# Gathers that wait for the expert groups of their own tile, in a decoder layer with a mixture of experts

## The edit

Each tile's first gather now waits for the number of stored groups that can hold its rows: the 20 static ones and 4 overflow groups for each tile of the half so far. Before, the first gather of a half waited for all 36 groups of the half. The tables of step times are made anew, with a start for each tile instead of one period, and with the normalising and finishing of the tail placed for each half.

```diff
+PAGES_A_TILE = EXTRA // PER_HALF
...
-PERIOD = 50.40
+TILE_FROM = (-4.37, 46.73, 98.75, 149.69, 201.51, 252.40, 303.71, 355.43)
 STEP_AT = {
-    "qkv0": -19.93, "qr0": -16.37, "qkv1": -12.15, "qr1": -11.31, "rope0a": -10.44, "rope0b": -10.26,
...
+    "qkv0": -32.33, "qr0": -31.70, "qkv1": -30.53, "qr1": -27.29, "qkv2": -23.81, "qr2": -21.52,
...
-E_FROM = (341.86, 556.18)
-E_PACE = (5.489, 7.264)
+E_FROM = (311.34, 634.74)
+E_PACE = (7.407, 12.833)
...
-TAIL_FROM = (639.17, 944.06)
-TAIL_PACE = (13.477, 16.246)
-NORM_AFTER, FINISH_AFTER = 0.01, 6.74
+TAIL_FROM = (580.90, 1014.15)
+TAIL_PACE = (25.774, 27.370)
+NORM_AFTER = (60.05, 36.01)
+FINISH_AFTER = (72.94, 49.69)
...
-            todo = [(t * PERIOD + at, 0, t, s) for s, at in STEP_AT.items() for t in range(TILES)]
+            todo = [(TILE_FROM[t] + at, 0, t, s) for s, at in STEP_AT.items() for t in range(TILES)]
...
                 t, b = divmod(i, BT)
+                if b == 0:
+                    stored = GROUPS * h + STATIC + PAGES_A_TILE // BLK * (t % PER_HALF + 1)
+                    for p in range(2):
+                        pool.wait_ge(y_stored[p], 16 * (stored // 2))
                 if i % (4 * PER_HALF) == 0:
                     pool.wait_ge(prow_ready, h + 1)
-                    for p in range(2):
-                        pool.wait_ge(y_stored[p], 16 * (GROUPS // 2) * (h + 1))
```

More of the change, by code:

```diff
@@ L44 @@
 FILLS = (PAGES - 1) // FILL
-PERIOD = 50.40
+TILE_FROM = (-4.37, 46.73, 98.75, 149.69, 201.51, 252.40, 303.71, 355.43)
 STEP_AT = {
[11 rows of a table removed]
[L59 to L62, removed]
[11 rows of a table added]
+    "th1": 88.33, "top": 88.60, "rep": 88.68, "sh": 88.94, "idx": 90.69, "pick": 90.73,
+    "shs": 91.08, "shy": 92.07, "xs": 93.91, "tot": 94.60, "cnt": 95.06, "page": 98.32,
+    "pl1": 101.77, "rk2": 105.10, "pl2": 109.28, "pos": 113.44, "pat": 113.85, "wt": 126.89,
+    "pw": 133.18,
 }
@@ L69 @@
 HEADS = ("hd00", "hd01", "hd10", "hd11")
-E_FROM = (341.86, 556.18)
-E_PACE = (5.489, 7.264)
+E_FROM = (311.34, 634.74)
+E_PACE = (7.407, 12.833)
 SUB_AT = (
-    {"tr0": 1.23, "tr1": 1.51, "xt0": 2.52, "xt1": 2.73, "dn0": 3.49, "dn1": 3.77, "y0": 5.17, "gt": 5.60, "y1": 5.99, "si": 7.56},
-    {"tr0": 0.94, "tr1": 2.88, "dn0": 3.66, "xt0": 3.90, "xt1": 4.62, "y0": 4.89, "dn1": 4.94, "gt": 5.86, "y1": 7.99, "si": 8.53},
+    {"tr0": -0.01, "tr1": 1.14, "xt0": 2.57, "xt1": 2.90, "dn0": 4.37, "dn1": 4.77, "y0": 5.33, "gt": 6.47, "y1": 7.63, "si": 7.91},
+    {"tr0": 10.84, "tr1": 11.05, "dn0": 14.60, "xt0": 15.15, "dn1": 15.21, "xt1": 16.51, "y0": 18.62, "gt": 19.17, "y1": 20.89, "si": 27.14},
 )
 NEXT = (("y0", "dn0", "dn1", "y1"), ("y0", "dn0", "dn1", "y1"))
-TAIL_FROM = (639.17, 944.06)
-TAIL_PACE = (13.477, 16.246)
-NORM_AFTER, FINISH_AFTER = 0.01, 6.74
+TAIL_FROM = (580.90, 1014.15)
+TAIL_PACE = (25.774, 27.370)
+NORM_AFTER = (60.05, 36.01)
+FINISH_AFTER = (72.94, 49.69)
 FIRST = (("ident", P), ("cols", 4), ("wo", P), ("center", P), ("wqkv", 3 * P))
@@ L261, in events @@
                     if i % BT == BT - 1:
-                        todo += [(now + NORM_AFTER, 2, i // BT, "norm"), (now + FINISH_AFTER, 2, i // BT, "finish")]
+                        todo += [(now + NORM_AFTER[h], 2, i // BT, "norm"), (now + FINISH_AFTER[h], 2, i // BT, "finish")]
             return sorted(todo)
```

## The computation

```python
x = _layernorm(x + _L0_attn_ref(x, ...))          # linear attention, 16 heads, no softmax
x = _layernorm(x + _L0_xattn_ref(x, ctx_1024, ...))   # a scan over the 128 positions
x = _layernorm(x + _L0_ffn_ref(x, ...))
# _L0_ffn_ref, NUM_EXPERTS = 160, TOP_K = 8, INTER = 64
probs = jax.nn.sigmoid(x @ router_w.T + expert_bias[None, :])
top_w, top_idx = jax.lax.top_k(probs, TOP_K)
top_w = top_w / (jnp.sum(top_w, axis=-1, keepdims=True) + 1e-09) * ROUTED_SCALE
combine = combine.at[jnp.arange(T)[:, None], top_idx].set(top_w)
h1w = jax.nn.silu(jnp.einsum('th,eih->eti', x, w_gate)) * combine.T[:, :, None]
routed = jnp.einsum('eti,ehi->th', h1w, w_down)
shared = jax.nn.silu(x @ w_gate_shared.T) @ w_down_shared.T
```

## The kernel as it stood

| what | value |
|---|---|
| time, median of 3 runs (lowest, highest) | 1013.37 us (1008.99, 1018.28) |
| the profiled execution's own time | 1020.46 us |
| its span | 1018.6 us |
| TensorE busy | 589.3 us (58%) |
| VectorE busy | 555.2 us (55%) |
| GpSimd busy | 522.0 us (51%) |
| ScalarE busy | 300.3 us (29%) |
| HBM over the span | 199 GB/s |

### Profiler output for the unedited kernel

How to read it: one execution, slowest core, us unless ns; L and a number is a source line. 1 busy time by engine, 2 the same in 40 slices (tenths; PEclk the granted TensorE clock), 3 DMA queues, 4 the chain that set the end, 5 groups by cost and what they waited for, 6 DMA issues and landing times.

```text
span 1018.6 us, 17720 instructions
## 1 busy us (share of the span) xinstructions
PE 589.3 (58%) x6338; PEld 442.5 (43%) x6338; DVE 555.2 (55%) x1800; ACT 300.3 (29%) x649; POOL 522.0 (51%) x530
## 2 busy tenths in 40 slices
PE   3757668495757759699695757757676760000000
PEld 1435445263534437567575646646565650000000
DVE  5155787838788887766662301213765474334243
ACT  2123233313332233643642334423343230000000
POOL 5000067471756657371563700273777656777773
PEclk9985959557685959799897678877998785555555
DMA  8996044110202231486788986999999962222221
GB/s 339 423 414 283 10 148 154 58 53 9 81 32 73 83 116 54 157 287 217 277 280 259 312 278 188 354 255 417 401 342 329 343 208 77 52 62 62 54 62 39
DMA packets 74892, 194.55 MB, mean 191 GB/s; under 512 B 14954, under 2 KB 35636, under 8 KB 71732
## 3 DMA queue, kind: packets, MB, share of 16 engines
q1 hardware_dynamic: 46900, 119.97, 34.0%
q0 software_dynamic: 16384, 33.59, 10.8%
q10 hardware_dynamic: 11520, 39.85, 10.2%
HBM read 108.32 MB, written 94.37 MB: 199 GB/s over the span
## 4 chain that ended last, share of the span: by engine, by line
PE 33%; DVE 19%; DMA 12%; POOL 12%; issue 10%; SPq 8%; ACT 5%; ACTq 0%; POOLq 0%; DVEq 0%
POOL energy L417 6%; SPq L336 6%; POOL q_head L417 6%; PE ps_e L906 4%; PE ps_f L974 4%; PE ps_e L1080 3%; DMA prods<-y_e 3%; DMA w_ring<-in_w_st 3%; PE ps_f L996 3%; DMA w_ring<-in_w_dyn 2%; PE ps_e L1110 2%; PE ps_f L1080 2%; PE ps_b L1040 2%; DVE nt L613 2%; PE ps_b L906 2%
## 5 line engine op out<-in xcount | busy, mean ns | idle before, releaser
L398 POOL DMA_INDIRECT rows<-x,pos_all x256 | 257.9, 1007 | 251.6 <-DVE pos_all L796 176.0
L417 POOL DMA_INDIRECT energy<-prods,prow x128 | 121.8, 951 | 133.1 <-issue 104.8
L417 POOL DMA_INDIRECT q_head<-prods,prow x128 | 121.5, 950 | 41.0 <-issue 38.9
L906 PE MATMUL ps_e<-first_s,x_ring 128*128 128x128 f32 x464 | 77.0, 318 | 49.6 <-DMA w_ring<-in_w_dyn 25.3
L848 DVE COPY y_e<-ps_e 128x512 f32<-128x512 f32 x36 | 24.9, 690 | 119.7 <-PE ps_e L1080 110.4
L906 PEld LDWEIGHTS ps_e<-first_s,x_ring 128*128 128x128 f32 x464 | 61.3, 164 | 63.5 <-DMA w_ring<-in_w_dyn 28.3
L1110 PE MATMUL ps_e<-xT_e,w_ring 128*64 128x128 f32 x928 | 75.0, 312 | 19.1 <-issue 18.4
L550 ACT ACTIVATE xT_e<-ps_e 128x512 f32<-128x512 f32 x108 | 61.6, 597 | 62.0 <-PE ps_e L906 61.4
L1110 PEld LDWEIGHTS ps_e<-xT_e,w_ring 128*64 128x64 f32 x928 | 59.5, 157 | 28.7 <-issue 23.4
L670 DVE TENSOR_TENSOR energy<-ps_f,later_s 128x512 f32<-128x512 f32 x64 | 41.3, 686 | 52.7 <-PE ps_f L974 52.7
L569 ACT ACTIVATE pre<-mix,shift,nt 128x128 f32<-128x128 f32 x32 | 13.2, 481 | 177.3 <-DVE shift L629 177.3
(11 more groups left out here) (185 smaller groups left out, 1217.5 us busy)
## 6 DMA issues: line engine op xcount, KB each, us to landing
rows<-x_ring SPq DMA_DIRECT2D x24, 1536.0 KB, 20.4
prods<-y_e ACTq DMA_DIRECT2D x72, 512.0 KB
x_ring<-rows SPq DMA_DIRECT2D x58, 512.0 KB
w_ring<-in_w_dyn SPq DMA_DIRECT2D x208, 96.0 KB
w_ring<-in_w_st SPq DMA_DIRECT2D x32, 512.0 KB
v_head<-in_w_dyn SPq DMA_DIRECT2D x48, 96.0 KB
rows<-x,pos_all POOLq DMA_INDIRECT x256
v_head<-in_w_st SPq DMA_DIRECT2D x8, 512.0 KB
```

What stands on the lines that cost most here:

```text
L398: pool.indirect_dma_start(out=rows[t // PER_HALF][:, :], out_offset=bass.IndirectOffsetOnAxis(ap=pos_all[:, t, b, k:k + 1], axis=0), in_=x ...
L417: pool.indirect_dma_start(out=pick_at(i)[:, k].bitcast(I32), out_offset=None, in_=prods[h][:, :], in_offset=bass.IndirectOffsetOnAxis(ap=p ...
L906: return pe.transpose(dst, src, ident_s)
```

## Measured

Faster: a run takes 7.4% less time than it did.

The changed kernel takes 939.31 us (median of 4 runs, 929.82 to 942.29) against 1011.85 us for the kernel before on the same chip. The ratio is 0.9259, with a 95% interval of 0.9176 to 0.9341: about 72 us less. The profiled execution took 942.29 us with a span of 940.5 us. The work is the same: GpSimd was busy for 524.2 us (522.0 before), VectorE for 555.2 us in both.

What follows compares the result with a forecast made beforehand. GpSimd's gathers were taken to bound the end: start at 785 to 795, 160 for gathers, 13 for the finish, about 963 against 1018.6 us. On the median that is 958 us, 925 to 995 in 8 of 10 cases.

Steps and rivals of the forecast that it cites:

- GpSimd bounds the end: 160 us of gathers and 13 us behind them: After the last expert product copy only the second half's 128 gathers remain, 1.25 us each, then 13 us of finish.
- The start, put at 785 to 795 us: Tile 4's gathers start after 24 of the second half's 36 groups instead of all; the twenty-fourth lands near 785 us.
- this may add to the gain: The earlier expert start in the new order may add to the gain; no size given.
- the last dozen groups lie denser: The second half's copies run from 655.7 to 841.0, 5.3 us a group, the last dozen a little denser.
- Tiles 5 to 7: Tile 5's 28 groups are there before GpSimd comes to it; the same holds for tiles 6 and 7.
- GpSimd must be free by then, and the first half's cut wait frees it: First half's gathers, waiting for 24 groups, may start some 40 us or more earlier and be through before 785.
- Gathers beside full DMA queues take some time back: DMA queues, already full at 750 to 800, may take some gain back by gathers beside weight loads; no size given.
- The other side: a new order that delays the attention tiles: Attention tiles 7 us later each, second half's stores end some 60 us later, about 1025 us; slower by over 1%: 0.06.

## Looking back

### Why the prediction was right, and what it left out

The kernel was forecast at 958 us (925 to 995) and took 939.31 us. The forecast gain was about 55 us, the measured one about 72.

The main cause is the one forecast: the last 128 gathers of GpSimd, those of the second half of the tokens, 160 us long at 1.25 us each, start before the last of the half's 36 expert groups is stored, at 766.93 us instead of 845.11 us. With the new waits, VectorE's sums of the gathered rows moved to fit them, and every attention and expert step in its old order, the kernel took 963.49 us against 1019.15 us; with the second half's old wait put back into the changed kernel, and that half's sums placed after the last group, it took 982.45 us instead of 939.31. The earlier experts of the new order give the rest, 2.0%.

That the time lies near the forecast rests in part on luck: the prediction priced the cut waits alone, and with these alone, in the old tables, the kernel took 1003.54 us.

- **GpSimd bounds the end: 160 us of gathers and 13 us behind them.** Right. In the changed kernel the second half's gathers run from 766.93 to 927.8, and the span ends 12.7 us later. The gathers did not speed up or slow down; only their start moved.
- **The start, put at 785 to 795 us.** The start is the landing of the second half's 24th group. This term was mis-sized: 766.93. It was read from the old schedule, in which the 24th group's store, issued at 777.66, lands near 784 us (an estimate from the 6.5 us that the same step took in the changed kernel). In the changed kernel that store is issued 17 us earlier, at 760.46; with the new waits and the attention and expert steps in their old order it was issued at 782.15, so the new order is what brings it forward. The prediction said that this may add to the gain and gave it no size. Its remark that the last dozen groups lie denser does not hold either: the stores of the first 24 and of the last 12 both come 5.3 us apart in the kernel before. The new step order with the old waits took 996.22 us, 2.0% less than before (1.2 to 2.9%), which is the part that was left out of the sum. Which of the moved steps does it was not separated. Tiles 5 to 7, which need 28, 32 and 36 groups, never waited, as forecast: behind the first of the 128 gathers GpSimd is idle for no more than 0.31 us at a time.
- **GpSimd must be free by then, and the first half's cut wait frees it.** Right. The size given, some 40 us or more earlier, would by itself have ended them only near 791 us and not before 785, but the first half's gathers start at 575.14 us instead of 655.38, 80 us earlier, and are through at 752.3. It was needed, too: with that wait put back, and the sums moved to later groups, GpSimd reached the second half's gathers at 791.73 us, straight behind the first half's, and the kernel took 968.30 us.
- **That nothing but the waits for stored groups and GpSimd's own queue holds a gather.** This step, taken without a word, failed, and the changed tables hid it. A gather also needs a free buffer, which VectorE gives by a sum, and the place of that sum is fixed in VectorE's order. With the new waits and the old tables the kernel took 1003.54 us (984.26 to 1024.52): in its trace the gathers started at 590.71 us, stood still for 78.57 us behind the first sum, and the 224 that were left ran from 709.03 us to the end. The trace of the kernel before showed this wait already, behind its first 32 gathers:

```profile
708.90 0.94 POOL L417 DMA_INDIRECT energy<-prods,prow  x1 [13.83 <-DVE mix L865]
```

An earlier start of the first half could not move this gather, as long as the first sum kept its place: it came at 708.90 us with the old waits and at 709.03 us with the new ones. The prediction spoke of the new tables only as something that moves the attention and the experts; their move of the sums is what makes the cut waits pay.
- **Gathers beside full DMA queues take some time back.** Not shown. ScalarE's copies of the second half's products are spread over 175.8 us in the changed kernel and over 185.3 us in the kernel before. With the second half's gathers held back to the end they took 170.6 us, and with both old waits in the new order 175.7 us, by one trace each. They took longer, 194.6 us, only with the first half's old wait put back; there VectorE also stood some 24 us waiting for gathers ahead of its sums, so full DMA queues are not shown to be the reason.
- **The other side: a new order that delays the attention tiles.** The opposite happened: the new order with the old waits took 996.22 us, less than before.

The Trainium skill, page "Perfetto Trace Analysis", section "DMA Instruction — SWDGE (GPSIMD)", says that the profile's end of such an instruction is the end of writing its descriptors, not of moving the data. The trace agrees, as VectorE's timeline of the changed kernel shows at the end (start, length, instruction, then the idle time ahead of it and what ended it):

```profile
929.26 0.35 DVE L869 SCALAR_TENSOR_TENSOR mix<-q_head,w_all,xs_all 128x128 f32<-128x128 f32 x1 [7.01 <-DMA q_head<-prods,prow]
929.65 2.68 DVE L869 SCALAR_TENSOR_TENSOR mix<-q_head,w_all,mix 128x128 f32<-128x128 f32 x7
```

The last gather's row on GpSimd ends at 927.76, and the sum that needs its data starts 1.5 us later, released by the DMA. So the 12.7 us after the queue are the last landing, one sum (about 3 us), the norm and the store.

### What to carry to other kernels

When a chain ends in one engine's own queue, ask for each of its waits what the first item really needs, and move the queue's start, not its length. A wait that is cut is worth only the distance to the next thing that holds the same queue: here a buffer that another engine frees, at a place fixed in that engine's order, and the items of the same queue ahead of it. So cut waits and the order of the consumers together, and price them in pairs: the second half's wait was worth some 43 us and the first half's some 26 us where the other was already cut, while the two and the sums that go with them gave about 55. And before you cut a wait, look in the old trace for the next one on the same queue: here a wait of 13.83 us behind the first sum, which grew to 78.57 us when the wait ahead of it was cut alone.

### What the runs showed of the hardware that was not expected

The gathers of 128 rows kept their pace whatever the DMA engines did: one in 1.25 us (0.94 us and a gap of 0.30) in the stretch with a DMA share of 1.04 (40 in 50 us, 37.87 us busy) and in the tail with a share of 0.20 (40 in 50 us, 38.07 us busy) alike.

Between two kernels with the same order of work in the first 550 us (the changed one and that with the second half's old wait) the first product copy came at 363.7 and 348.4 us. TensorE's granted clock differed (columns: window, length in us, busy time and number of instructions of TensorE, weight loads, VectorE, ScalarE and GpSimd, mean granted clock as a share of full speed, DMA share, GB/s; the changed kernel first):

```profile
0.00:100.00 100.00, 69.44 (x618) 40.43 (x619) 47.03 (x127) 27.45 (x73) 14.51 (x13) 1.00 0.92 373
100.00:200.00 100.00, 80.42 (x740) 53.49 (x742) 80.72 (x281) 32.43 (x82) 44.45 (x42) 0.64 0.25 91
```

```profile
0.00:100.00 100.00, 66.93 (x627) 38.63 (x628) 48.83 (x133) 28.09 (x75) 14.51 (x13) 0.90 0.92 373
100.00:200.00 100.00, 78.83 (x856) 51.19 (x856) 84.02 (x301) 34.40 (x88) 52.67 (x50) 0.73 0.27 96
```

The run with full speed in the first 100 us had 0.64 in the next and got fewer instructions done there (740 matmuls against 856, 281 instructions of VectorE against 301). Two more kernels with this order, the one with both old waits and the one with the first half's old wait, had 1.00 in the first 100 us, then 0.68 and 0.70, and their first product copies came at 365.2 and 362.1 us. One trace's attention stretch is therefore good to some 15 to 20 us only, and the sizes above are taken from medians and ratios where there are any. That the clock alone makes this spread is not shown.
